# Dense stages of three graph layers, run inside their passes over the edges

**Profiler page.** How to read it: one execution, slowest core, us unless ns; L and a number is a source line. 1 busy time by engine, 2 the same in 40 slices (tenths; PEclk the granted TensorE clock), 3 DMA queues, 4 the chain that set the end, 5 groups by cost and what they waited for, 6 DMA issues and landing times.

```text
span 9145.3 us, 94448 instructions
## 1 busy us (share of the span) xinstructions
PE 3749.1 (41%) x17786; PEld 3247.1 (36%) x17787; DVE 3059.9 (33%) x5765; ACT 750.4 (8%) x2319; POOL 6079.4 (66%) x6325
## 2 busy tenths in 40 slices
PE   3333333344333333335333333336413444444566
PEld 2333333344333333333333333333213444444454
DVE  4222222234222222224111111112535555555665
ACT  0000000001000000000000000000201222222230
POOL 6777777754777777771777777772077777767714
PEclk7565555555655555555555555655655656666675
DMA  1111111112222222221111111111534444434421
GB/s 53 27 27 27 27 27 27 27 29 51 53 53 53 53 52 53 53 52 33 27 27 27 27 27 27 27 27 24 171 90 106 120 113 116 110 108 112 125 65 24
DMA packets 573547, 519.39 MB, mean 57 GB/s; under 512 B 355517, under 2 KB 355517, under 8 KB 573314
## 3 DMA queue, kind: packets, MB, share of 16 engines
q0 software_dynamic: 200704, 212.34, 11.0%
q1 hardware_dynamic: 344226, 245.94, 9.6%
q10 hardware_dynamic: 28384, 58.61, 1.7%
HBM read 414.84 MB, written 100.74 MB: 56 GB/s over the span
## 4 chain that ended last, share of the span: by engine, by line
POOL 52%; issue 23%; DVE 12%; DVEq 5%; PE 4%; DMA 2%; ACT 1%; POOLq 0%; SPq 0%; ACTq 0%
POOL gat L561 51%; DVEq L264 2%; DVE oh L1114 2%; DMA rel_d<-sum_t 1%; DVE sel L1326 1%; DVE sel L1330 1%; PE p_b L926 1%; POOL trip_s L580 1%; DVE sum_t L1349 1%; PE p_a L862 0%; PE p_all L795 0%; DVE toh L1337 0%; DVEq L1318 0%; DVEq L1322 0%; PE p_all L789 0%
## 5 line engine op out<-in xcount | busy, mean ns | idle before, releaser
L561 POOL DMA_INDIRECT gat<-x_d,idx x3136 | 2958.4, 943 | 1298.2 <-issue 1127.9
L789 PE MATMUL p_all<-oh,msg 128*66 128x128 f32 (+1 forms) x6272 | 1420.9, 420 | 2507.1 <-ACT msg L634 1272.5
L789 PEld LDWEIGHTS p_all<-oh,msg 128*66 128x66 f32 (+1 forms) x6272 | 1277.9, 228 | 2650.2 <-DVE oh L1114 2650.2
L561 POOL DMA_INDIRECT gat<-rel_d,idx x1568 | 1534.0, 978 | 934.0 <-issue 475.5
L561 POOL DMA_INDIRECT gat<-in_x,idx x1568 | 1484.8, 947 | 496.6 <-issue 485.0
L1114 DVE SCALAR_TENSOR_TENSOR oh<-dstf,fine_col,p_b 128x512 f32<-128x512 f32 x1578 | 1106.7, 743 | 441.3 <-issue 304.4
L789 PE MATMUL p_all<-oh,gat 128*64 128x128 f32 x3136 | 710.4, 420 | 1263.1 <-DMA gat<-x_d,idx 1263.1
L789 PEld LDWEIGHTS p_all<-oh,gat 128*64 128x64 f32 x3136 | 638.5, 226 | 1334.7 <-issue 1312.6
L1126 DVE TENSOR_TENSOR sum_t<-sum_t,p_all 64x128 f32 (+1 forms) x588 | 165.0, 281 | 2722.1 <-PE p_all L789 2722.1
L926 PE MATMUL p_b<-oh,msg 128*72 128x128 f32 x3136 | 658.0, 398 | 78.0 <-DVE msg L1339 49.7
L926 PEld LDWEIGHTS p_b<-oh,msg 128*72 128x72 f32 x3136 | 599.7, 225 | 95.6 <-issue 84.2
(11 more groups left out here) (263 smaller groups left out, 3436.7 us busy)
## 6 DMA issues: line engine op xcount, KB each, us to landing
he_d<-gat ACTq DMA_DIRECT2D x196, 288.0 KB
ea<-he_d SPq DMA_DIRECT2D x196, 288.0 KB
ea<-in_edge_attr SPq DMA_DIRECT2D x196, 256.0 KB, 2.6
gat<-x_d,idx POOLq DMA_INDIRECT x3136
drow<-dst_d SPq DMA_DIRECT2D x196, 256.0 KB, 3.4
rel_d<-sum_t SPq DMA_DIRECT2D x14, 2016.0 KB, 7.1
gat<-in_x,idx POOLq DMA_INDIRECT x1568
gat<-rel_d,idx POOLq DMA_INDIRECT x1568
```

What stands on the lines that cost most here:

```text
L561: nc.gpsimd.indirect_dma_start(out=gat[:, q, s, 0:width], out_offset=None, in_=table, in_offset=bass.IndirectOffsetOnAxis(ap=idx[:, q, s:s ...
L789: ins = nc.tensor.matmul(p_sum[0:width, 0, 0:W], lhs(q, s), oh[:, 0, s, :], start=(s == 0), stop=(s == S - 1))
```

**Starting point.**

- median of 3 runs (lowest to highest): 9147.88 us (9142.01 to 9150.16)
- profiled execution: 9147.17 us
- its span: 9145.3 us
- POOL busy: 6079.4 us, 66% of the span
- PE, PEld, DVE busy: 3749.1, 3247.1, 3059.9 us
- ACT busy: 750.4 us
- granted TensorE clock, mean: 0.595
- chain that ended last: POOL 52%, issue 23%, DVE 12%

**Task.**

```python
# N = 12500 nodes, E = 200000 edges sorted by dst, D = 64, R = 8 relations
agg = segment_sum(x[src] * edge_weight, dst); w_sum = segment_sum(edge_weight, dst)       # layer 1
out = x @ W_self.T + (agg / w_sum) @ W_neigh.T + bias
x = layernorm(x + out / norm(out))
h = x + segment_sum(relu(x[src] + edge_attr), dst)                                        # layer 2
x = layernorm(x + relu(h @ W1 + b1) @ W2 + b2)
h = segment_sum(concat(x[dst], x[src] - x[dst]) @ W.T + b, dst)                           # layer 3
x = layernorm(x + leaky_relu(batchnorm(h)))                 # mean and variance over all the nodes
x = layernorm(x + x @ W_self + b_self + sum_over_r(gat_r(x)))                             # layer 4
```

**Modification.** The dense stage of layers 1, 2 and 3 (up to the sums of layer 3, not its batch norm) is cut into steps, and each engine does a step of it behind a group of the same layer's pass. Block b is taken from 2 groups behind the end of its own 14 groups on; the last block is left for behind the pass. The sums of two groups are in flight, in two banks and two one-hot buffers. The norms work in a spare bank of PSUM (`yn`). A check at the start (`early`) sets the same flag as an unsorted order of the edges; where the flag is set, all four passes are done again at the end in the old way. The rows of x are padded to whole blocks ahead of the launch.

Shown below: the loops, SyncE's part, and layer 1 on the engines; layers 2 and 3 are cut in the same way.

```diff
+SETTLE = 2
...
+        def behind_the_pass(eng, step, more=0):
+
+            for i in range(BODY):
+                step(0, i)
+            with eng.Fori(0, G // BODY - 1) as it:
+                for i in range(BODY):
+                    step(it, BODY + i)
+            for i in range(CH + SETTLE + more):
+                step(G // BODY - 2, 2 * BODY + i)
+
+        def block_of(it, c):
+
+            if c < CH + SETTLE:
+                return None, None, None
+            k, j = (c - CH - SETTLE) // CH, (c - CH - SETTLE) % CH
+            return j, it * 2 + k, k % 2
+
+        def live(c):
+            return c < 2 * BODY
+
+        def slot_turn(it, c):
+            return it * (BODY // Q) + c // Q
 
...
+            def pass_io(n):
+
+                def io(it, c):
+                    d, q = c - Q, c % Q
+                    if Q <= c < 2 * BODY:
+                        t = it * BODY + c
+                        wait_for(sp, s_free[q], slot_turn(it, c) + (1 + IT * n))
+                        sp.dma_start(idx[:, q, :], src_p[:, bass.ds(t, 1), :].rearrange("p a s -> p (a s)"))                            .then_inc(s_idx[q], 16)
+                        if n == 1:
+                            sp.dma_start(ea_slot[q], ea_d[bass.ds(t, 1), :, :].rearrange("a p e -> (a p) e"))                                .then_inc(s_ea[q], 16)
+                    if d == 2 * BODY:
+                        first_indices(n + 1, (src_p, src_p, key_d)[n])
+                    k = (d - 10) // CH
+                    if d >= 10 and (d - 10) % CH == 0 and not (d > 2 * BODY):
+                        wait_for(sp, s_xfree[n], it * 2 + (k + 1))
+                        sp.dma_start(xs[:, k % 2, :, :], rows(X[n], it * 2 + k)).then_inc(s_xs[k % 2], 16)
+                    j, b, u = block_of(it, d)
+                    if n < 2 and j == 12:
+                        wait_for(sp, s_y[n], b + 1)
+                        sp.dma_start(rows(Y[n], b), yo[:, u, :, :]).then_inc(s_yst[u], 16)
+                    if n < 2 and j == 13:
+                        wait_for(sp, s_yst[u], it * 16 + 16 * ((d - CH - SETTLE) // CH // 2 + 1 + NI * stored[n]))
+                        sp.sem_inc(s_yfree[n], 1)
+
+                if n:
+                    sp.wait_ge(s_xfree[n - 1], NB + 2)
+                behind_the_pass(sp, io, Q)
+                if n < 2:
+                    sp.sem_inc(s_table, 1)
+
...
+            def stage0(it, u, b):
+                wait_for(act, s_block, b + 1)
+                copies0(it, u, b)
+
+            copies0 = stage_in(0, D + 2)
+
+            def pass0(it, c):
+                j, b, u = block_of(it, c)
+                if c == 0:
+                    shared(0)
+                if j == 2:
+                    stage0(it, u, b)
+                if j == 6:
+                    square_root(0, b, 0, 2)
+                if j == 10:
+                    square_root(0, b, 1, 2)
+
...
+            def add_up(n, it, c, width, lhs):
+
+                t = it * BODY + c
+                if n < 2:
+                    wait_for(pe, s_msg, t + (1 + G * n))
+                else:
+                    wait_for(pe, s_gat[c % Q], it * (128 * BODY // Q) + 128 * (c // Q + 1 + 2 * IT))
+                for s in range(S):
+                    if s % (S // 2) == 0:
+                        wait_for(pe, s_oh[n][s // (S // 2)], t + 1)
+                    ins = nc.tensor.matmul(p_sum[0:width, c % 2, 0:W], lhs(s), oh[:, c % 2, s, :],
+                                           start=(s == 0), stop=(s == S - 1))
+                ins.then_inc(s_agg[n], 1)
+
+            def turn_block(n, it, c, u, b):
+                wait_for(pe, s_xs[u], it * 16 + 16 * ((c - CH - SETTLE) // CH // 2 + 1 + NI * n))
+                wait_for(pe, s_stage[n], b + 1)
+                transposes(n, D, lambda t: xs[:, u, t, :])
+
+            def pass0(it, c):
+                j, b, u = block_of(it, c)
+                if live(c):
+                    add_up(0, it, c, D + 2, lambda s: msg[:, c % 2, s, 0:D + 2])
+                if j == 1:
+                    turn_block(0, it, c, u, b)
+                if j == 3:
+                    wait_for(pe, s_stage[0], b + 2)
+                    wait_for(pe, s_xfree[0], b + 2)
+                    for t in range(BT):
+                        nc.tensor.matmul(p_a[:, 0, t * D:(t + 1) * D], tile(xt, u, t, D + 1), wt["ws65"][:, :],
+                                         start=True, stop=True)
+                        ins = nc.tensor.matmul(p_b[:, 0, t * 66:(t + 1) * 66], tile(stage, u, t, 66), wn66[:, :],
+                                               start=True, stop=True)
+                    ins.then_inc(s_mm[0], 1)
+
...
+            early = work[0:1, 0:NB - 1]
+            ch(vec.scalar_tensor_tensor(out=early, in0=wrows[0:1, 0, CH + SETTLE + 1:G - CH + SETTLE + 1 + 1:CH],
+                                        scalar=float(FW), in1=fine_col[0:1, BC // FW:NP // FW:BC // FW],
+                                        op0=ALU.mult, op1=ALU.is_lt))
+            ch(vec.tensor_reduce(out=r1[0:1, 0:1], in_=early, op=ALU.max, axis=AX.X))
+            ch(vec.tensor_tensor(falls[0:1, 1:2], falls[0:1, 1:2], r1[0:1, 0:1], ALU.max))
...
+            def normal_rows(n, per, b, u):
+                wait_for(dve, s_sqrt, b * per + (roots_upto[n] + per))
+                ch(vec.reciprocal(r2[:, :], r2[:, :]))
+                wait_for(dve, s_yfree[n], b + 1)
+                vec.tensor_tensor(yo[:, u, :, :], yn, spread(r2), ALU.mult).then_inc(s_y[n], 1)
+
...
+            def add_up(n, it, c, width):
+
+                t = it * BODY + (c - 1)
+                if c % BODY == 0:
+                    at_group[(c - 1) % 2] = within(group_windows(dve, 0, t)[0], (NP - 1) // FW)
+                at = at_group[(c - 1) % 2]
+                wait_for(dve, s_agg[n], t + 1)
+                part = sum_t[0:width, bass.ds(at * FW, W)]
+                return vec.tensor_tensor(part, part, p_sum[0:width, (c - 1) % 2, 0:W], ALU.add)
+
+            def one_hots(n, it, c):
+                t = it * BODY + c
+                at = at_group[c % 2] = within(group_windows(dve, 0, t)[0], (NP - 1) // FW)
+                g = t if isinstance(t, int) else dve.snap(t)
+                for h in range(2):
+                    half_one_hot(c % 2, g, at, h).then_inc(s_oh[n][h], 1)
+
...
+            def pass0(it, c):
+                j, b, u = block_of(it, c)
+                ch.start()
+                if live(c):
+                    t, q = it * BODY + c, c % Q
+                    wait_for(dve, s_gat[q], it * (128 * BODY // Q) + 128 * (c // Q + 1))
+                    w = of_group(edge_w, t)
+                    vec.tensor_copy(msg[:, c % 2, :, D], w)
+                    vec.tensor_tensor(msg[:, c % 2, :, 0:D], gat[:, q, :, 0:D], by_tile(w, D), ALU.mult)\
+                        .then_inc(s_msg, 1)
+                    one_hots(0, it, c)
+                    wait_for(dve, s_msg, t + 1)
+                    dve.sem_inc(s_free[q], 1)
+                if 1 <= c <= 2 * BODY:
+                    ins = add_up(0, it, c, D + 2)
+                    if j == 1:
+                        ins.then_inc(s_block, 1)
+                        wait_for(dve, s_block, b + 1)
+                    else:
+                        ch(ins)
+                elif j == 1:
+                    vec.memset(r1[0:1, 0:1], 0.0).then_inc(s_block, 1)
+                if j == 4:
+                    wait_for(dve, s_mm[0], b + 3)
+                    nb = bank(p_b, 0, D + 2)
                     ch.add(vec.tensor_copy(deg[:, bass.ds(b * BT, BT)], nb[:, :, D + 1]))
                     ch(vec.tensor_scalar_max(r1[:, :], nb[:, :, D], 1e-8))
                     ch(vec.reciprocal(r1[:, :], r1[:, :]))
-                    ch(vec.tensor_tensor(ya[:, :, :], nb[:, :, 0:D], bc(r1[:, :].unsqueeze(2), 128, BT, D), ALU.mult))
-                    ch(vec.tensor_tensor(ya[:, :, :], ya[:, :, :], own, ALU.add))
-                    ch(vec.tensor_tensor(yb[:, :, :], ya[:, :, :], ya[:, :, :], ALU.mult))
-                    ch(vec.tensor_reduce(out=r1[:, :], in_=yb[:, :, :], op=ALU.add, axis=AX.X))
-                    dve.sem_inc(s_sqrt_in, 1)
-                    wait_reg(dve, s_sqrt, b * 2 + 1)
+                    ch(vec.tensor_tensor(ya[:, :, :], nb[:, :, 0:D], spread(r1), ALU.mult))
+                    ch(vec.tensor_tensor(yn, ya[:, :, :], bank(p_a, 0, D), ALU.add))
+                if j == 5:
+                    square_sum(r1)
+                if j == 7:
+                    wait_for(dve, s_sqrt, b * 2 + 1)
                     ch(vec.tensor_scalar_max(r1[:, :], r1[:, :], 1e-12))
                     ch(vec.reciprocal(r1[:, :], r1[:, :]))
-                    ch(vec.tensor_tensor(ya[:, :, :], ya[:, :, :], bc(r1[:, :].unsqueeze(2), 128, BT, D), ALU.mult))
-                    wait_reg(dve, s_xs[u], it * 16 + 16 * (1 + NI * 0))
-                    ch(vec.tensor_tensor(ya[:, :, :], ya[:, :, :], xs[:, u, :, :], ALU.add))
```

(254 more changed lines are left out.)

398 lines of the change are left out of this document (256 added, 142 removed).

**Effect.** The kernel now needs 4.2% less time.

The changed kernel takes 8760.0 us (8753.46 to 8766.03, 8 runs) against 9148.33 us for the kernel before: a ratio of 0.9576, interval 0.9566 to 0.9587, 388 us less.

The account below looks back on a forecast made before the run. GpSimd's gathers were taken to pace the passes, with GpSimd standing still between them. Moving dense work under the gathers gains 395 us, less 10 us for stalls: 9148 - 395 + 10 = 8763 us, range 8715 to 8840 us.

Parts of the forecast that it names:

- GpSimd paces the passes at 1.25 us a gather and 10 us a group: Passes over the edges: 32 gathers per 40 us on GpSimd, with TensorE busy 14.76 us and VectorE 9.15 us.
- 110 us of moved VectorE work in a pass: Under the gathers: VectorE gets some 110 us of work in a 1,960 us pass, filling no 10 us step.
- 35 us and 30 us for layers 1 and 2: Gaps ahead of passes 2 and 3: what stays after the move, giving gains of 138 us and 140 us.
- some 20 us for layer 3 up to the batch norm: Third gap: of 137 us from last sum to batch norm, some 20 us stay, so 117 us are gained.
- the gain in the gaps was put at 395 us: Three gaps between gather passes: gains of 138, 140 and 117 us, together 395 us.
- 12 us a block: Dense stage before the change: 172.6 us over 14 blocks, about 12 us each in steady state with two overlapped.
- 10 us for stalls in the loops: Pass loops: some 10 us taken off the gain for stalls.
- dense steps hold up groups by more than the four slots absorb: In the passes: over 11 us in each of 42 blocks eats all the gain, about 9220 us; chance of slower 0.04.
- the second sum in flight makes the passes shorter: Passes: next group no longer waits for the last sum; raised with a follow-up, nearer 8760 than 9148 us, no chance given.

**Why the prediction was right.**

**The main cause.** The kernel became 388 us faster because GpSimd no longer stands still while the dense stages of layers 1 to 3 run: its gaps between the gather passes fell from 172.6, 170.4 and 384.4 us to 30.2, 24.1 and 263.1 us, 410.0 us in all, and the passes took the moved work with only 17.1 us more. With layer 1 alone put back, its gap was 173.2 us again, the other two stayed, and the kernel took 8886.7 us instead of 8760.0.

**What sets the pace.** The prediction said that GpSimd paces the passes at 1.25 us a gather and 10 us a group, with room on the other engines. That held: in pass 2 VectorE is busy 13.73 of 40 us in a stretch with its dense steps and TensorE 19.63 in one with its own, and GpSimd still places 33 gathers in each. The estimate of 110 us of moved VectorE work in a pass fits layer 1: in 280 us of pass 1, a seventh of the pass, VectorE is busy 84.7 us where it was 69.2. The same stretch of pass 2 has 75.3 us against 64.0, so some 80 us a pass (an estimate from these rows).

**What stays in the gaps.** The estimates were 35 us and 30 us for layers 1 and 2, and some 20 us for layer 3 up to the batch norm; 30.2, 24.1 and 15.0 us were measured. Each was 5 to 6 us high, so the gain in the gaps was put at 395 us and was 410 us. The prediction named the right parts of the gap but gave none of them a price, so that the estimates came this close is in part luck. What stays is one serial chain, here in the changed kernel behind pass 1 (chain of waits: start, length, what):

```profile
1988.10 3.06 DMA gat<-in_x,idx
...
1993.34 3.67 PE p_all L1028 x16
...
1998.96 0.90 ACT xt L692
...
2004.63 0.64 DVE work L1504
...
2014.49 0.64 DVE work L1449
2015.14 2.44 DMA x_d<-work
2018.04 1.15 issue
2019.19 0.94 POOL gat L640
```

The last group lands, is summed, its block goes through copies, products and VectorE's norms, and is stored. The prediction's 12 us a block (the gap divided by its 14 blocks, which overlapped in pairs) gave no more than an order of size; a block alone takes some 20 us here, from the ScalarE copy at 1998 us to the end of the store.

**What is given back.** The prediction took off 10 us for stalls in the loops; 17.1 us were given back, and by another way. GpSimd waited no longer within the passes (955.1 us of idle time against 955.2 us ahead of the gathers of passes 2 and 3). 12.1 of the 17.1 us are in pass 2. There, gathers that begin while VectorE adds two operands from SBUF end late by nearly what is left of the add. In 26 of the first 28 groups, whose code is unrolled, VectorE's add came 0.06 to 0.19 us ahead of a gather instead of just behind one. With two copies of one column put ahead of the add in those groups, pass 2 fell from 1969.0 to 1958.5 us with no long gather; with the add put across the next gather in the loop it rose to 2022.6 us. Pass 1 grew by 4.4 us, with 12 gathers made late during another VectorE instruction with two SBUF operands; the two kernels that move the add in pass 2, whose pass 1 is the changed kernel's, took 1973.6 and 1972.9 us there, like the 1973.1 us of the kernel before, so this part is no fixed price of the change. The term of 10 us was put down to the wrong cause. That the time came within 3 us is luck in part: 15 us too little in the gaps and 7 us too little given back make 385 us forecast against 393 us in the profiled executions, and the medians lie 388 us apart.

**The ways it could have ended otherwise.** That dense steps hold up groups by more than the four slots absorb was priced at 9220 us (11 us in each of 42 blocks, though only 39 were moved; some 10 us in each of these would already eat the gain). It did not come, even when each group's sum was awaited in its own step (8748.5 us, not to be told from 8760.0). That the second sum in flight makes the passes shorter was the strongest other account of the gain: alone on the kernel before it took 9146.9 us, a ratio of 0.9999.

**What to carry to other kernels.**

Where one engine paces a pass and stands still between passes, read its longest waits: their sum, less the serial chain of the last block and the work that has to stay there, is what moving the work between under the pass can bring, as long as the moved work fits beside the pace (here 3 passes, 410 of 727 us of gaps). Buffers that let two items overlap brought nothing here, where neither of the two sets the pace. Work moved beside GpSimd's gathers is placed so that VectorE's instructions with two operands in SBUF do not begin just ahead of a gather; in this kernel a shift of 0.4 us did it.

**What the runs showed of the hardware.**

A gather of 128 rows by indirect DMA holds GpSimd for 0.94 us in pass 2 and the next begins 0.30 us later; one that begins within a VectorE add of two SBUF operands takes up to 1.46 us. At 2040.85 us a gather began with 0.61 us of the add to come and took 0.50 us more; in the kernel with the add put across the next gather, one at 2418.86 us had 0.38 us to come and took 0.27 us more. A gather that began up to 0.26 us ahead of the add took 0.94 to 0.95 us, as did one that began beside VectorE's one-hots, copies and products with an operand in PSUM.

The Trainium skill, "SBUF — State Buffer", section "SBUF: two separate sides", says that VectorE and GpSimd share a pair of ports as an exclusive lock, which a VectorE instruction with two SBUF inputs takes against a GpSimd operation that reads SBUF, and that whichever starts first keeps it for the whole instruction while the other waits. For an add that starts first the trace agrees, with the numbers above; the late end is 0.11 to 0.13 us shorter than the rest of the add in all 26 cases. For a gather that starts first it does not: adds that began 0.04 to 0.26 us into a gather took 0.69 us as ever, although the gather had over 0.6 us to go. Only adds that began within 0.05 us of a gather's start were longer, up to 0.77 us.

Between the unrolled groups, whose waits go by a constant, and the loop, whose waits go by a register, the add moved by some 0.2 us against the gather, and that decided on which side of the gather's start it fell. No run changed the kind of wait alone, so the cause of this shift is not shown. The number of long gathers beside the unrolled groups of pass 2 was 26 in the profile of the changed kernel, and 15 and 13 in two kernels with the same code for those groups, so this code does not fix it. Each kernel has one trace; whether the number changes from one execution to the next is not shown.
